# A two-layer graph kernel: SyncE's wait for stored rows, moved behind the next group's stores

## The diff under test

In the last stage, after the stores of group f have been issued, SyncE waited for those same stores to land and then loaded a later group into their place. Now, after the stores of group f have been issued, it waits for the stores of group f - 1 and loads into the place of group f - 1. The semaphore and the count that it waits for are those of the older group. The order of the loads among themselves changes with that: the load of group 7, which needs no landed store and stands ahead of the stores of group 2, comes ahead of the load of group 6; likewise 10 ahead of 9. Nothing else is touched.

```diff
                 for j in range(SIZES[f]):
                     ...
                     sp.wait_ge(s_o3, k + 1)
                     sp.dma_start(out[bass.ds(b * P, n), :], part[f][0:n, j, D:2 * D]).then_inc(s_ow[f % PARTS], 16)
+
                 for later_f, f0 in STORED.items():
-                    if f0 == f:
-                        sp.wait_ge(s_ow[f % PARTS], of_part(f) * 16)
+                    if f0 == f - 1:
+                        sp.wait_ge(s_ow[f0 % PARTS], of_part(f0) * 16)
                         load(later_f)
```

## The program it belongs to

```python
h = relu(layernorm(x));  x = x + sage_layer(h, src, dst, ...)       # layer 0
h = relu(layernorm(x));  x = x + attention_layer(h, src, dst, ...)  # layer 1

# attention_layer, after h has been formed from x @ W.T + b and a magnitude:
scores = h[src] @ a_s + h[dst] @ a_t
ex = exp(scores - segment_max(scores, dst)[dst])
agg = segment_sum(h[src] * ex, dst) / (segment_sum(ex, dst) + 1e-10)
h_combined = h + agg
un = max(norm(h_combined), 1e-15)
h_poincare = tanh(un) * h_combined / un
n = norm(h_poincare)
out = where(n > 0.95, h_poincare * 0.95 / (n + 1e-8), h_poincare)
```

## Where the time went without the edit

| what | value |
|---|---|
| median of 3 runs | 4260.11 us |
| the profiled execution, its time and its span | 4262.47 us, 4260.4 us |
| busy over the span: PE, DVE, ACT, POOL | 69%, 62%, 42%, 73% |
| GpSimd's 98 fetches of maxima (L1828), each | 1.02 us |
| VectorE's combines (L1951) and finishes (L1957), each | 0.47 us |
| SyncE's 16 stores from 4231.21 us on | 12.95 us |

### Its profile

One profiled execution on the slowest core, in us unless ns is written; L12 is line 12 of the kernel. 1 busy time (PEld: TensorE's weight loads), 2 busy tenths in 40 slices (PEclk: granted clock), 3 DMA queues, 4 the chain that ended last, 5 costly groups with the idle time before them and its releaser, 6 DMA issues. The chain is left out here.

```text
span 4260.4 us, 81232 instructions
## 1 busy us (share of the span) xinstructions
PE 2941.3 (69%) x9815; PEld 1899.0 (45%) x9815; DVE 2650.8 (62%) x9258; ACT 1792.6 (42%) x5295; POOL 3102.1 (73%) x3264
## 2 busy tenths in 40 slices
PE   1477777777776777676747777777777677767760
PEld 1245555555554445454524444444444444444430
DVE  6666666666665666565536666565665555655576
ACT  4122222222121221111237666666766566656576
POOL 3677777777777777777477777777777777777775
PEclk8697888888887888788868777877877777877775
DMA  7454444445444444444344444444444444444457
GB/s 268 146 143 138 139 140 137 140 140 143 137 136 136 137 142 137 137 137 136 101 107 111 110 110 111 110 110 110 110 111 110 109 110 110 110 109 110 109 167 246
DMA packets 344756, 560.24 MB, mean 132 GB/s; under 512 B 156601, under 2 KB 238208, under 8 KB 342652
## 3 DMA queue, kind: packets, MB, share of 16 engines
q0 software_dynamic: 154080, 413.45, 35.8%
q10 hardware_dynamic: 76938, 79.31, 5.6%
q1 hardware_dynamic: 113330, 63.54, 5.4%
HBM read 487.37 MB, written 70.25 MB: 131 GB/s over the span
## 5 line engine op out<-in xcount | busy, mean ns | idle before, releaser
L883 POOL DMA_INDIRECT ring<-table,idx_st x3126 | 2969.3, 950 | 1053.3 <-issue 897.8
L1239 DVE TENSOR_TENSOR acc<-acc,bank 128x257 f32 x1660 | 699.8, 422 | 583.0 <-PE bank L1152 484.8
L1701 DVE SCALAR_TENSOR_TENSOR acc<-acc,fcol,bank 128x257 f32 x1660 | 795.2, 479 | 251.3 <-PE bank L1483 136.2
L1152 PE MATMUL bank<-ring,onehot 128*128 x1760 | 640.8, 482 | 417.4 <-DMA ring<-table,idx_st 239.2
L1483 PE MATMUL bank<-ring,extra 128*128 x1656 | 650.3, 513 | 30.3 <-DVE acc L1701 18.7
L1483 PE MATMUL bank<-ring,onehot 128*128 x1664 | 639.8, 508 | 43.7 <-ACT onehot L1547 30.5
L1540 ACT ACTIVATE work<-iota,loc_st 128x128 f32<-128x128 f32 x1660 | 634.0, 387 | 28.6 <-issue 13.9
L1152 PEld LDWEIGHTS bank<-ring,onehot 128*128 128x128 f32 x1760 | 357.9, 229 | 608.6 <-issue 579.7
L1152 PE MATMUL bank<-ring,extra 128*128 x1560 | 525.2, 443 | 106.3 <-DVE onehot L1247 71.5
L1547 ACT ACTIVATE onehot<-work,wcol,nwcol 128x128 f32<-128x128 f32 x832 | 401.0, 482 | 136.9 <-DVE acc L1701 129.4
L1483 PEld LDWEIGHTS bank<-ring,extra 128*128 128x128 f32 x1656 | 359.0, 245 | 191.4 <-issue 138.7
(11 more groups left out here) (287 smaller groups left out, 2936.6 us busy)
## 6 DMA issues: line engine op xcount, KB each, us to landing
ring<-table,idx_st POOLq DMA_INDIRECT x3126
own_rows<-work ACTq DMA_DIRECT2D x196, 128.0 KB
ring<-own_rows SPq DMA_DIRECT2D x8, 2048.0 KB, 8.3
table<-work ACTq DMA_DIRECT2D x98, 129.0 KB
ring<-in_x SPq DMA_DIRECT2D x14, 896.0 KB, 7.8
table<-ring ACTq DMA_DIRECT2D x14, 896.0 KB, 4.9
work<-table ACTq DMA_DIRECT2D x97, 128.0 KB
work<-in_x ACTq DMA_DIRECT2D x97, 128.0 KB
```

Source lines behind the costliest of these rows:

```text
L883: pool.indirect_dma_start(ring[:, at:at + width], None, table, bass.IndirectOffsetOnAxis(idx_st[k][:, i:i + 1], 0)).then_inc(signal, 16)
L1152: nc.tensor.matmul(psum[VB[(k + i) % VIS]][:, 0:ACW], hot_of(k, i), ring[:, bass.ds(at, ACW)], start=True, stop=True).then_inc(s_prod0, 1)
L1239: nc.vector.tensor_tensor(at, at, psum[VB[(k + i) % VIS]][:, 0:ACW], ALU.add).then_inc(s_acc0, 1)
L1701: nc.vector.scalar_tensor_tensor(at, at, fcol[u][:, i:i + 1], psum[VB[(k + i) % VIS]][:, 0:ACW], ALU.mult, ALU.add).then_inc(s_acc1, 1)
```

## Measured

The edit hardly moved the run time (-0.35%).

Timed side by side, the kernel after the change takes 4240.62 us (median of 9 runs, 4238.77 to 4252.15) and the kernel before 4256.95 us (median of 9, 4252.48 to 4260.22). The ratio is 0.9965, with a 95% interval of 0.9957 to 0.9974: 11 to 18 us less.

What follows compares the result with a forecast made beforehand. SyncE's queue was taken to set the end; with its waits emptied, VectorE's end at 4244.5 us, last two store issues to about 4245.3 and 1.8 us gave about 4247, 13 us less; forecast 4246.5 us, range 4243 to 4251.5.

Steps and rivals of the forecast that it cites:

- SyncE catches up, and the span ends 1.8 us after the last issue: Kernel end: SyncE issues the last two stores at 0.68 us each as blocks appear, up to about 4245.3; span ends about 4247.
- 27.6 us of waits is more than the backlog: SyncE's queue, last stage: emptying seven waits for landed stores, 27.6 us, outweighs its lag of about 14 us behind VectorE.
- The late load of group 5 may hold VectorE up by 4 us: Group 5's load moves from 4150.27 to about 4156, lands between 4164 and 4170, needed at 4165.62; VectorE stands still up to 4 us.
- Most of this is hidden in VectorE's waits for fetched maxima: VectorE, last stage: most of the up to 4 us is hidden, as 12.1 us of waits for fetched maxima follow right afterwards.
- The feared slowdown: Late group 5 load and new queue neighbours hold VectorE up group after group, ending some 20 us later, near 4265; slower 0.02.
- The last fetches may land sooner, worth a microsecond: End of last stage: loads from 8 on come earlier, so the last fetches may land sooner, worth a microsecond or so.

## Review

### Why the prediction was right about the cause and missed the time

**The main cause.** The kernel's end was set by SyncE, which issues loads and stores in program order and stood still 27.6 us in all until a group's stores had landed, with finished blocks behind it. It ended 15.9 us after VectorE's last block. With each wait behind the next group's stores these waits are gone, and the end comes 2.4 us after VectorE: 13.5 us. With the waits alone put back and the loads left late, the kernel was as slow as before (its time over that of the kernel before was 0.9995, 0.9985 to 1.0004; with the change it is 0.9965). With only the last three waits moved it gained about half (0.9983), and the end came 8.1 us after VectorE.

The Trainium skill, in "DMA: Bandwidth & Descriptors", section "Anatomy of one DMA — SWDGE (gpsimd) path", says that a wait on a semaphore happens in the sequencer that issues, and that DMA engines themselves wait for none. The trace agrees for SyncE's queue, though the section is on GpSimd's: with 27.6 us of waits on it the DMA engines fell to between 1 and 4 tenths busy ahead of each of the seven loads that waited; without them they stayed near full for most of the stage. The same page's "Rules for kernel authors" advises issuing a DMA early, computing, and waiting for it late; here other stores stand in the place of the computing, and the late wait is worth 11 to 18 us.

**SyncE catches up, and the span ends 1.8 us after the last issue: right.** The last store was issued by 4248.28 us, 0.6 us after VectorE's last block, and the span ended 1.8 us later.

**27.6 us of waits is more than the backlog: right for the end, but by less than it looked.** From the first store to the last one of group 11, SyncE needed 113.7 us before (4140.31 to 4253.98) and 94.8 us after (4145.08 to 4239.83). The rows of before that this rests on:

```profile
4140.31 7.63 SPq L1854 DMA_DIRECT2D out_x<-ring  x8
...
4244.67 9.31 SPq L1854 DMA_DIRECT2D out_x<-acc  x12
```

That is 18.9 us, not 27.6. Most of the other 8.7 us came back as slower issuing, some 7 us by the rows of the timeline: a load took up to 2.94 us to issue where 0.33 to 0.43 us was usual, and eight stores up to 8.21 us. SyncE was 19.6 us behind VectorE at the end of group 11 before and 2.2 us after; the last two groups, for which VectorE pauses, let it catch up.

**The late load of group 5 may hold VectorE up by 4 us: the size was right, the load was not.** Group 5's load was issued at 4158.95, took 8.2 us to land and was needed at 4170.56, 11.6 us after its issue; nobody waited. The next one, of group 6, which now stands behind the load of group 7 and group 2's stores, was issued at 4167.32 and VectorE waited for it until 4181.14, 2.4 us. Measured from the first fetch it went out 3.1 us later than before, but it also took 5.8 us longer to land (13.7 us, 7.9 before). So most of the price lay in a slower landing and less in the late issue: the wait that held SyncE up had also left the queue empty for the load behind it. With the waits put back, the four 2 MB loads into `ring` of this stretch landed in 8.2 us in the median again; with the change it was 13.7.

**Most of this is hidden in VectorE's waits for fetched maxima: right, as far as single traces show.** VectorE's end lies 149.9 us after GpSimd's first fetch before, and 150.2 after. With that load put back to its old place, its wait went and the waits for maxima rose from 8.0 to 13.7 us, and VectorE ended 151.3 us after the first fetch, no earlier. With all loads another group later, 8.6 us of waits for loads were hidden as well. The limit shows in the run with the waits put back: 14.4 us of waits for loads moved VectorE's end to 153.5 us. The feared slowdown, group after group to 4265 us, did not come.

**The last fetches may land sooner, worth a microsecond: not shown.** The stream of 98 fetches, first start to last start, took 129.0 us before and 127.9 after, and VectorE ended no earlier against its start.

**The time: the level was wrong, while the gain held as far as the runs can tell.** The forecast took VectorE's last block from one traced execution, added the last two issues and 1.8 us to the end, and so came to 4246.5 us, 13.6 us under the 4260.11 us that it started from; its range left only 3.5 us downwards. The step that failed is this starting level. It was the median of three runs; over nine, timed beside the new kernel, the median of before was 4256.95, 3.2 us lower. When the last stage is reached is not fixed to a few microseconds: in six traces (before, after and four variants), with the same code up to there, GpSimd's first fetch started between 4084.4 and 4097.5 us. From 4256.95, 13.6 us leads to 4243.35, just inside the range.

The other 2.7 us, from 4243.35 to 4240.62, lies within the scatter: single runs of the kernel after spread over 13.4 us. The gain of 13.6 us, a ratio of 0.9968, lies inside the measured interval, as does the traced 13.2 us. Two variants whose waits were nearly emptied too, so that the span ended 2.4 us after VectorE, were timed later: with waits and loads two groups later the kernel took 4246.06 us, with the load of group 6 put back 4245.31, and the kernel before 4259.02 (25 runs), so they took 13.0 and 13.7 us less. That speaks for about 13 us, but the kernel after was not timed again beside them, and whether its own gain is 13 or 16 us stays open.

### What to carry to other kernels

When the last transfers are issued well after the last computing engine is done, read the waits of the issuing queue: a wait for one's own stores, in program order, delays everything behind it, and moving it behind the next batch can empty it without another buffer. Price the later loads against the engine that consumes them, but look first whether that engine waits on another stream anyway, since such waits hide a late load until they are used up. Don't count removed waits at full length where they were also the time in which the transfer engines drained. And give a forecast of a whole time at least the spread of single runs: a gain of a few tenths of a percent can be read well from one trace, while the level it is taken from moves by as much.

### What the runs showed of the hardware

Issuing a DMA from SyncE does not cost a fixed time. A store's issue took 0.33 us in the median, before and after, and eight of them in a row 6.2 to 7.6 us before. After the change a single issue took up to 2.40 us for a store and 2.94 us for a load, and with the load of group 6 put back one store took 4.70 us. A wait that is removed can come back as slow issuing: of 27.6 us, 18.9 were gained.

That the DMA engines are busy is not enough for this. With the waits and loads two groups later they moved 325 GB/s between 4135 and 4220 us, as with the change (327 between 4145 and 4230), and no single issue there took longer than 0.63 us. In that run the loads from 4134 us on were issued singly, at least 5 us apart; after the change and with the load of group 6 put back, the long issues came 7 to 10 us after two or three such loads had been issued within 2 us. Before, pairs of loads also went out together, but behind a queue that a wait had emptied, and there no issue took longer than 0.97 us. That fits a queue filled by large loads and stores, but no run varied this alone, so the reason is not shown.

A load behind an emptied queue landed sooner. Group 6's load of 2 MB took 7.9 us where SyncE had waited for its stores ahead of it, and 13.7 us where it stood behind another load and eight stores.
